# A PSUM bank of its own for the last third layer, split result copies and later adds of gathered rows

**Profile.** How to read it: one execution, slowest core, us unless ns; L and a number is a source line. 1 busy time by engine, 2 the same in 40 slices (tenths; PEclk the granted TensorE clock), 3 DMA queues, 4 the chain that set the end, 5 groups by cost and what they waited for, 6 DMA issues and landing times.

```text
span 204.0 us, 4375 instructions
## 1 busy us (share of the span) xinstructions
PE 189.0 (93%) x1566; PEld 115.2 (56%) x1566; DVE 128.0 (63%) x424; ACT 83.5 (41%) x207; POOL 50.8 (25%) x80
## 2 busy tenths in 40 slices
PE   7479997899999998999999999999999999999780
PEld 7378664578864444466566566566546546534560
DVE  0136799678977656847347347347898947465771
ACT  2203658663528335155245245245165165322200
POOL 8213321013367377782000000000000000005710
PEclk9999999999999999999999999999999999999999
DMA  5899999999312399999999999999999999931212
GB/s 198 273 365 415 426 389 428 401 443 367 115 40 80 93 347 402 412 408 438 404 425 434 401 444 418 384 267 408 421 437 414 389 432 413 416 119 32 61 31 80
DMA packets 19297, 65.65 MB, mean 322 GB/s; under 512 B 2323, under 2 KB 11473, under 8 KB 17102
## 3 DMA queue, kind: packets, MB, share of 16 engines
q1 hardware_dynamic: 17742, 63.22, 79.0%
q0 software_dynamic: 1536, 2.19, 3.4%
HBM read 59.87 MB, written 6.49 MB: 325 GB/s over the span
## 4 chain that ended last, share of the span: by engine, by line
PE 76%; DVE 10%; DMA 5%; issue 4%; SPq 2%; POOL 1%; ACT 0%; POOLq 0%; DVEq 0%
PE bank L1403 28%; PE bank L1388 9%; PE bank L1370 8%; PE bank L1421 7%; DMA xp<-in_xp 5%; PE bank L1378 5%; PE bank L1437 2%; PE bank L1109 2%; PE bank L1490 1%; PE bank L1128 1%; PE bank L1250 1%; PE bank L1295 1%; DVE wt L941 1%; PE bank L1129 1%; PE bank L1331 1%
## 5 line engine op out<-in xcount | busy, mean ns | idle before, releaser
L1403 PE MATMUL bank<-ring,xp 128*64 128x512 f32 x240 | 57.1, 597 | 0.0
L1403 PEld LDWEIGHTS bank<-ring,xp 128*64 128x64 f32 x240 | 24.4, 137 | 18.3 <-issue 10.6
L850 DVE TENSOR_TENSOR xp<-bank,biases 128x512 f32<-128x512 f32 x32 | 22.0, 692 | 15.9 <-PE bank L1388 15.4
L480 POOL DMA_INDIRECT qk_area<-results_d,sl x8 | 8.0, 1006 | 93.9 <-issue 93.9
L941 DVE COPY wt<-bank 64x96 f32<-64x96 f32 x64 | 16.3, 255 | 21.9 <-PE bank L1437 20.9
L594 ACT ACTIVATE xp<-bank 128x512 f32<-128x512 f32 x16 | 9.6, 597 | 33.1 <-PE bank L1403 33.1
L1388 PE MATMUL bank<-cst,xp 128*128 128x128 f32 x128 | 21.0, 286 | 0.5 <-ACT xp L589 0.4
L598 ACT ACTIVATE xp<-xp 128x512 f32<-128x512 f32 x15 | 9.5, 630 | 24.6 <-DVE xp L850 24.6
L1388 PEld LDWEIGHTS bank<-cst,xp 128*128 128x128 f32 x128 | 13.4, 140 | 10.1 <-issue 7.3
L1370 PE MATMUL bank<-ring,wt 128*64 128x256 f32 x128 | 17.3, 392 | 0.2 <-DVE xt L845 0.2
L1109 PE MATMUL bank<-wt,xp 128*128 128x192 f32 x48 | 8.9, 335 | 3.9 <-DMA xp<-in_xp 3.4
(11 more groups left out here) (235 smaller groups left out, 339.5 us busy)
## 6 DMA issues: line engine op xcount, KB each, us to landing
ring<-in_experts SPq DMA_DIRECT2D x16, 2048.0 KB, 16.2
ring<-in_experts SPq DMA_DIRECT2D x16, 768.0 KB, 15.9
ring<-in_experts SPq DMA_DIRECT2D x16, 352.0 KB, 12.2
slots_d<-blank SPq DMA_DIRECT2D x2, 1536.0 KB, 23.1
xp<-in_xp SPq DMA_DIRECT2D x4, 384.0 KB, 8.8
kx<-slots_d SPq DMA_DIRECT2D x15, 96.0 KB, 15.2
results_d<-wt SPq DMA_DIRECT2D x14, 96.0 KB, 11.4
ring<-in_experts SPq DMA_DIRECT2D x1, 1024.0 KB, 16.9
```

Source lines behind the costliest of these rows:

```text
L850: dve.tensor_tensor(out[:].rearrange("p (k s) -> p k s", s=CAP), bank_[:].rearrange("p (k s) -> p k s", s=CAP), pair_bias(pair, k).to_broa ...
L1403: last = mm(out[q, :], hidden[:, k, q], ring[:, s, c:c + HID], start=k == 0, stop=k == HT - 1)
```

**Timings so far.**

| what | before |
|---|---|
| time, median of 3 runs | 204.31 us (204.16 to 206.93) |
| the profiled execution: its own time, and the span of its trace | 205.88 us, 204.0 us |
| TensorE's granted clock | 0.999 of full speed |
| busy: PE, PEld, DVE, ACT, POOL | 189.0, 115.2, 128.0, 83.5, 50.8 us |
| DMA moved | 65.65 MB, 322 GB/s over the span |

**Reference program.**

```python
scores = softmax(xt @ gate_w.T)                       # 512 x 32
topk_w, topk_idx = top_k(scores, 2)                   # two experts for each token
topk_w = topk_w / (topk_w.sum(-1) + 1e-20)
h = gelu(xt @ W1[e] + b1[e])                          # 192 -> 512
h = gelu(h @ W2[e] + b2[e])                           # 512 -> 512
z = h @ W3[e] + b3[e]                                 # 512 -> 64
out_all[e] = z @ Wl[e] + bl[e]                        # 64 -> 192
y = (out_all[topk_idx] * topk_w).sum(over the two)    # added to the residual h
```

**Change tried.** Layer 3 of the last place (16) writes bank 6 and not bank 5, and no longer waits for the copies of place 15; layer 4 of place 16, which still writes banks 5 and 7, has that wait instead. For places 15 and 16 VectorE copies the first expert's half of the results and ScalarE the other, with a semaphore `second_half` of its own, for which TensorE also waits. The weighted adds of the gathered rows of tiles 2 and 3 move behind the last result copies, and each of tiles 2 and 3 now stands ahead of one of the two last adds: tile 2, first half, tile 3, second half. Tiles 0 and 1 stay where they were.

```diff
@@ -224,6 +224,7 @@
         s_pool = sem("s_pool")
         mine_done, main_a, ends_b = (sem(n) for n in "mine_done main_a ends_b".split())
         first_pool, own_rank = sem("first_pool"), sem("own_rank")
+        second_half = sem("second_half")
 
         HALF_1 = (bank[1][:, 0:NH], bank[6][:, NH:HID])
         GATE = (bank[5][:, 0:E], bank[6][:, 0:E], bank[1][:, 0:E], bank[5][:, E:2 * E])
@@ -231,6 +232,7 @@
         COUNTS = bank[4][:, 2 * E:3 * E]
         NEAR_A, NEAR_B = (bank[i][:, 0:NEAR * P].rearrange("p (u s) -> p u s", u=NEAR) for i in (0, 3))
         OUT = bank[5][:, CAP:CAP + D]
+        LAST_Z = bank[6][:, 0:CAP]
         OUT_BY = (bank[5][:, CAP:CAP + D // 2], bank[7][:, 0:D // 2])
 
         block = ctx.enter_context(nc.Block())
@@ -642,6 +644,16 @@
 
                 act.wait_ge(hot_ps, n + 1)
                 act.activation(hotT[n if isinstance(n, int) else 0], bank[7][:], ACT.Copy).then_inc(hot_read, 1)
+
+            def second_results(u):
+
+                s = u % RING
+                act.wait_ge(o_ps, u + 1)
+                act.wait_ge(s_ob[s], u // RING * 16 + 1)
+                for c in range(2):
+                    last = act.activation(ob[64:P, s, c * (D // 2):(c + 1) * (D // 2)],
+                                          OUT_BY[1][64 * c:64 * c + 64, :], ACT.Copy)
+                last.then_inc(second_half, 1)
 
             act.wait_ge(gsub, 1)
             act.activation(ge, gs, ACT.Exp).then_inc(gexp, 1)
@@ -666,6 +678,8 @@
                 step(0, k, PLACES)
                 if k < LOOP_END + 3:
                     turn_hot(k - LOOP_END)
+            for u in (PLACES - 2, PLACES - 1):
+                second_results(u)
             act.wait_ge(xlist_done, 1)
             extra = act.value_load(xlist[0:1, COUNT:COUNT + 1], min_val=0, max_val=EXTRA)
             with act.If(extra > 1):
@@ -927,15 +941,16 @@
 
             def bottle(u, pair):
                 dve.wait_ge(l3_ps, u + 1)
+                from_ = LAST_Z if isinstance(u, int) and u == PLACES - 1 else bank[5][:, 0:CAP]
                 for half in range(2):
                     q = slice(64 * half, 64 * half + 64)
-                    last = dve.tensor_scalar(zbd[q, q], bank[5][q, 0:CAP], b3[q, bass.ds(pair, 1)], None, ALU.add)
+                    last = dve.tensor_scalar(zbd[q, q], from_[q, :], b3[q, bass.ds(pair, 1)], None, ALU.add)
                 last.then_inc(z_done, 1)
 
             def results(u, s, sent):
                 dve.wait_ge(o_ps, u + 1)
                 dve.wait_ge(s_ob[s], sent)
-                for e in range(2):
+                for e in range(1 if isinstance(u, int) and u >= PLACES - 2 else 2):
                     q = slice(64 * e, 64 * e + 64)
                     for c in range(2):
                         last = dve.tensor_copy(ob[q, s, c * (D // 2):(c + 1) * (D // 2)],
@@ -1011,12 +1026,16 @@
                     last.then_inc(y0_done, 1)
                     dve.wait_ge(y0_done, 2 * half + k + 1)
 
+            def add_half(so_far, half, signal):
+
+                dve.wait_ge(cmb_ps, so_far * 2 + (half - 1))
+                y = y0[:, 2 * half:2 * half + 2, :].rearrange("p t d -> p (t d)")
+                dve.tensor_tensor(y, y, bank[half][:, 0:2 * D], ALU.add).then_inc(signal, 1)
+
             def add_combined(so_far, signal):
 
                 for half in range(2):
-                    dve.wait_ge(cmb_ps, so_far * 2 + (half - 1))
-                    y = y0[:, 2 * half:2 * half + 2, :].rearrange("p t d -> p (t d)")
-                    dve.tensor_tensor(y, y, bank[half][:, 0:2 * D], ALU.add).then_inc(signal, 1)
+                    add_half(so_far, half, signal)
 
             def add_picked(t):
 
@@ -1030,8 +1049,8 @@
 
                 if k in (13, 14):
                     base_rows(k - 13)
-                if k in (16, 17):
-                    add_picked(k - 15)
+                if k == 16:
+                    add_picked(1)
             add_bias(0, 0, 1, hb2, bank[4], tb_ps, a2_done)
             rows_in(2, 0)
             bottle(0, 0)
@@ -1070,8 +1089,9 @@
                     one_hot(k - LOOP_END, 2 * (k - LOOP_END) - 1 if k > LOOP_END else -1)
                 step(0, k, total=PLACES, own=own)
                 aside(k)
-            add_picked(TILES - 1)
-            add_combined(3, cmb_done)
+            for half in range(2):
+                add_picked(2 + half)
+                add_half(3, half, cmb_done)
             extra = dve.value_load(xlist[0:1, COUNT:COUNT + 1], min_val=0, max_val=EXTRA)
             with dve.If(extra > 1):
                 dve.wait_ge(s_out, 32)
@@ -1412,13 +1432,16 @@
                     return
                 pe.wait_ge(s_hi[s], arrived)
                 pe.wait_ge(g2_done, u + 1)
-                if not (isinstance(u, int) and u == 0):
+                z = bank[5][:, 0:CAP]
+                if isinstance(u, int) and u == PLACES - 1:
+                    z = LAST_Z
+                elif not (isinstance(u, int) and u == 0):
                     pe.wait_ge(o_done, u)
                 for half in range(2):
                     q = slice(64 * half, 64 * half + 64)
                     for k in range(HT):
                         c = HI + (half * HT + k) * BOT
-                        last = mm(bank[5][q, 0:CAP], ring[:, s, c:c + BOT], h2T[b][:, k, q], start=k == 0,
+                        last = mm(z[q, :], ring[:, s, c:c + BOT], h2T[b][:, k, q], start=k == 0,
                                   stop=k == HT - 1)
                 last.then_inc(l3_ps, 1)
 
@@ -1430,6 +1453,9 @@
                     pe.wait_ge(z_done, u + 1)
                 if bank_7_free:
                     pe.wait_ge(hot_read, bank_7_free)
+                if isinstance(u, int) and u == PLACES - 1:
+                    pe.wait_ge(o_done, u)
+                    pe.wait_ge(second_half, 1)
                 for e in range(2):
                     q = slice(64 * e, 64 * e + 64)
                     for c in range(2):
@@ -1482,6 +1508,8 @@
 
                 if half == 0:
                     pe.wait_ge(o_done, n + (STORED + 1))
+                    if isinstance(n, int) and n >= 1:
+                        pe.wait_ge(second_half, n)
                     pe.wait_ge(hot_read, n + 1)
                     if isinstance(n, int) and n == 0:
                         pe.wait_ge(x_done, PLACES)
```

**Outcome.** Change in run time: -1.2%.

| what | before | after |
|---|---|---|
| time, median | 205.62 us (204.16 to 207.19, 4 runs) | 202.37 us (202.13 to 203.22, 4 runs) |
| ratio after / before | | 0.9876, 95% interval 0.9828 to 0.9924 |
| profiled execution, span of its trace | 205.88, 204.0 us | 202.35, 200.5 us |
| start of place 15's fourth layer | 192.21 us | 191.09 us |
| from there: first of the last adds ends | 7.2 us | 4.83 us |

What follows compares the result with a forecast made beforehand. A chain of short TensorE-VectorE handovers bounds the last 12 us; 1.5 us from the adds plus the stores' spacing make 1.9 us, 204.3 - 1.9 = 202.4 us, range 201.7 to 203.6, within 2% at 0.95.

Steps and rivals of the forecast that it cites:

- Layer 3 without its wait for the copies: Place 16's layer 3 runs right behind layer 4 of place 15, at about 192.65 us instead of 194.20.
- Split copies: Place 15's result copies take about 0.5 us on each of two engines in parallel, where VectorE alone took 1.06.
- The last eight products: The last eight combine products on TensorE run from about 195.5 to 197.1 us, 2.3 us earlier.
- The two gathered tiles: Their weighting, 1.7 us, stands behind the last copies; the second's gather lands at about 196.8 us, just not delaying it.
- The forecast of the second add: The second of the two last adds on VectorE ends at about 198.4 us instead of 199.97.
- The feared way to a slower kernel: Added gathered tile and ScalarE's copies each over 1 us late: 204.9 us; slower by over 2% was given 0.02.
- the last one: Second store, no longer issued right behind the first, starts at about 198.5 us instead of 200.45, 1.9 us earlier.
- The part behind it: From the second store's start to the kernel's end: stays at 3.5 us.
- the main term: Shorter TensorE and VectorE handovers at the end: second add about 198.4 us instead of 199.97, a gain of 1.5 us.
- the 1.9 us: Whole forecast gain: the second store starts 1.9 us earlier, taken off 204.3 us to give 202.4.

Runs made afterwards that it cites:

- the repeat: The whole change run once more, unaltered, against the kernel before: 202.89 us, ratio 0.9895 (0.9832 to 0.9959).

**Why the prediction was right.**

The main cause of the measured gain is the shorter chain of handovers between TensorE and VectorE behind place 15. Counted from the start of that place's fourth layer, the second of the last adds ended at 7.76 us before and at 6.19 us with the change, in both of its traces: 1.57 us. With nothing but the PSUM bank of its own for the last third layer the second add came 1.10 us earlier (kernel 204.16 us, ratio 0.9945), with nothing but the copies split over VectorE and ScalarE 1.08 us (203.29 us, 0.9918), and with nothing but the later weighted adds 0.46 us later (204.67 us, 0.998: no difference shown); bank and split together gave only 0.97 us, and all three 1.57. So the parts do not add up, and this is why:

- Layer 3 without its wait for the copies: forecast 1.55 us earlier, measured 1.67 us (0.32 against 1.99 us behind the start of the fourth layer). With the bank alone only 1.10 us of it reached the second add: the rest went into VectorE, whose copies and weighted tiles then formed an unbroken sequence.
- Split copies: forecast about 0.5 us on each engine, measured 0.50 us on ScalarE and 0.52 on VectorE, reading banks 7 and 5 at the same time from 193.75 on. The Trainium skill, PSUM — Partial Sum Buffer, Specifications (TRN2), says that ScalarE and VectorE can access PSUM in parallel at full bandwidth "as long as there's no bank collision"; the trace agrees, a copy taking 0.24 us on ScalarE and 0.25 to 0.26 on VectorE beside each other, and 0.25 to 0.26 in the trace before, where VectorE copied alone.
- The last eight products: forecast 2.3 us earlier; the copies they need end at 3.18 us instead of about 5.55, 2.4 us earlier.
- The two gathered tiles take 1.7 us of VectorE behind the copies, and the forecast had the landing of the last gather "just" not delay them. In the trace it landed 4.5 us into the tail and tile 3 was begun at 4.7 (4.6 and 4.7 in the repeat). The forecast of the second add, at 198.4 where it had been 199.97 (1.57 us), is the 1.57 us that was measured. The agreement needed a quick gather: it landed 2.6 us after its issue here, and one that took 2.9 us, as one trace had, would have used up the margin.
- When that gather lands also decides what the other parts are worth. With bank and split but tile 3 left ahead of both adds, VectorE waited 1.49 us for it and the second add came at 6.79 us, 0.60 us later than with the whole change. About 0.3 us of that is this trace's late landing (2.9 us after the issue and not 2.6), so moving the adds is worth an estimated 0.3 to 0.6 us once the other two parts are in, and it costs 0.46 us without them.
- The feared way to a slower kernel, the added gathered tile and ScalarE's copies each over 1 us late, did not come up: ScalarE's last copies ended at 194.25 and VectorE's at 194.27, and with tile 2 weighted VectorE still waited 0.17 us for the products.
- The step that the runs do not bear out is the last one, a further 0.4 us because the second store no longer stands behind the first. It put the second issue at 200.45 before, half a microsecond after its data; the trace before shows it at 200.00, 0.03 us after its data, and lasting 1.46 us. With the change it also came 0.03 us after its data. So nothing had held its start back: the second issue came 1.57 us earlier, the gain of the chain and no more, and not 1.9. The part behind it, forecast to stay at 3.5 us, fell from 4.0 to 3.2 us, because the store landed 2.2 us after its issue where it had taken 3.0. That is not shown to be the work of the change: with the first store of the changed kernel held back by 0.77 us, so that the issues were 0.56 us apart again, the kernel took 202.31 us (the unaltered change took 202.89 us in the same comparison), and 3.1 us passed from the second issue to the end. Over eight traces that stretch lies between 3.1 and 4.0 us, and the 0.8 us is within it.

The gain came out right because the main term, 1.5 us, was right, and the measured ratios are wide: 0.9876 (0.9828 to 0.9924) is 2.5 us with 1.6 to 3.5 around it, and the repeat gave 0.9895 (0.9832 to 0.9959). The chain's 1.57 us would be 0.992, at the edge of the first interval. The rest is not attributed. That 202.4 us was forecast and 202.37 us measured is luck: the 1.9 us were taken from 204.3 us, the median of three runs before, which is 205.62 us over four, and 0.4 of the 1.9 us was not there to be had. The difference of the two spans, 3.5 us, is no measure of the change: 1.1 us of it arose at the start, where the second input tile's matmuls began at 10.50 us in one trace and at 9.29 us in the other, in code that is the same.

That bank and split without the later adds took 202.4 us, as little as the whole change, shows the limit of the total times here: 0.6 us of the chain is less than what the arrival of the input and the stores scatter.

**What to carry to other kernels.**

When a tail is a chain of handovers, list for each engine what it must still do behind the last shared point, and also when the last gather lands: each relief is worth only what the next of these lets through, and so three edits that gave 1.10, 1.08 and -0.46 us alone gave 1.57 us together. Here the last gather now lands only 0.1 to 0.2 us ahead of its use, so a further relief of TensorE or VectorE ahead of it could bring no more than about that. Work that waits for a late transfer belongs behind work that doesn't. Measure such a tail from a common instruction near the end and not by spans or totals, which here scattered by more than the effect; and before a coincidence of two traces (an end 4.5 us behind the first store, twice) is read as a cause, shift that one event and look.

**What the runs showed of the hardware that was not expected.**

- Two stores of 192 KB issued 0.45 to 0.56 us apart took 0.92 to 1.99 us from the start of the first issue to the end of the second, and 3.1 to 4.0 us from the second issue to the end, with the same code. The one case with a 1.46 us issue also had the 4.0 us end, but a case with a short second issue (0.39 us) had 3.9. The spread lies in the landing: the second store landed 2.0 to 3.0 us after its issue, and the end followed the landing by 0.9 to 1.1 us in every trace.

- The start of place 15's fourth layer varied from 190.80 to 192.98 us over eight traces of kernels that are the same up to there, and followed the arrival of the second input tile: that tile's matmuls began between 9.03 and 10.74 us in the seven traces that show their start by itself, and the fourth layer followed 181.4 to 182.2 us later in each.
